# S4D decoder layer on one core: the mode weights moved to VectorE, a third table buffer, another order of the head, and score banks taken two at a time

**Profile.** How to read it: one execution, slowest core, us unless ns; L and a number is a source line. 1 busy time by engine, 2 the same in 40 slices (tenths; PEclk the granted TensorE clock), 3 DMA queues, 4 the chain that set the end, 5 groups by cost and what they waited for, 6 DMA issues and landing times.

```text
span 689.4 us, 9663 instructions
## 1 busy us (share of the span) xinstructions
PE 591.6 (86%) x3132; PEld 384.4 (56%) x3132; DVE 496.8 (72%) x1014; ACT 400.0 (58%) x556; POOL 318.9 (46%) x365
## 2 busy tenths in 40 slices
PE   5545987972669588999999999999999999899996
PEld 2235555751537364454776655578565478453585
DVE  7958963384537885897857879766879786678782
ACT  3872653320234255996573878773778774677760
POOL 0778473485332446452263632343725243744351
PEclk9776998995875677999999999999999999999999
DMA  8493301676160000000000000000000000000000
GB/s 243 168 345 137 101 2 48 174 200 108 12 275 30 0 1 0 1 0 0 2 1 0 17 10 8 1 1 0 10 15 1 8 2 1 8 17 8 0 9 23
DMA packets 19874, 34.26 MB, mean 50 GB/s; under 512 B 7280, under 2 KB 14193, under 8 KB 18353
## 3 DMA queue, kind: packets, MB, share of 16 engines
q1 hardware_dynamic: 15441, 29.46, 13.9%
q10 hardware_dynamic: 4384, 4.20, 2.0%
HBM read 21.94 MB, written 10.65 MB: 47 GB/s over the span
## 4 chain that ended last, share of the span: by engine, by line
PE 64%; DVE 18%; ACT 6%; issue 5%; POOL 5%; DMA 2%; DVEq 0%; ACTq 0%; POOLq 0%; SPq 0%
PE banks L797 20%; PE banks L887 8%; PE banks L892 8%; PE banks L842 4%; PE banks L864 3%; PE banks L819 3%; PE banks L854 3%; PE banks L742 3%; PE banks L687 3%; PE banks L677 2%; PE banks L828 2%; PE banks L713 2%; DVE arena L1520 2%; DVE stats L1429 2%; PE banks L879 2%
## 5 line engine op out<-in xcount | busy, mean ns | idle before, releaser
L1252 POOL TENSOR_TENSOR arena<-arena 128x1024 f32<-128x1024 f32 x64 | 125.8, 1965 | 156.7 <-ACT arena L1101 155.7
L797 PE MATMUL banks<-arena 128*128 128x512 f32 x384 | 174.6, 596 | 5.2 <-issue 3.6
L797 PEld LDWEIGHTS banks<-arena 128*128 128x128 f32 x384 | 69.8, 190 | 83.1 <-issue 76.5
L1101 ACT ACTIVATE arena<-arena 128x1024 f32<-128x1024 f32 x64 | 73.5, 1149 | 7.7 <-DVE arena L1518 3.2
L1103 ACT ACTIVATE arena<-arena 128x1024 f32<-128x1024 f32 x64 | 73.5, 1149 | 2.1
L1520 DVE SCALAR_TENSOR_TENSOR arena<-arena 128x1024 f32<-128x1024 f32 x48 | 63.8, 1330 | 1.7
L1225 POOL TENSOR_SCALAR arena<-mv 128x1 f32<-128x1 f32 (+1 forms) x40 | 14.1, 353 | 105.6 <-DVE mv L1430 104.2
L887 PE MATMUL banks<-arena 128*128 128x256 f32 x256 | 58.4, 381 | 2.5 <-DVE tok L1556 1.2
L991 ACT COPY arena<-banks 128x512 f32<-128x512 f32 (+1 forms) x64 | 34.1, 533 | 45.3 <-PE banks L789 29.4
L892 PE MATMUL banks<-arena 128*128 128x256 f32 x256 | 57.9, 379 | 0.0
L1005 ACT ACTIVATE tok<-tok,arena,rstd 128x256 f32<-128x256 f32 x48 | 27.9, 598 | 51.1 <-POOL arena L1230 50.2
(11 more groups left out here) (180 smaller groups left out, 1098.7 us busy)
## 6 DMA issues: line engine op xcount, KB each, us to landing
scr_x<-arena SPq DMA_DIRECT2D x16, 256.0 KB, 2.3
arena<-scr_x SPq DMA_DIRECT2D x2, 2048.0 KB, 13.6
scr_z<-arena ACTq DMA_DIRECT2D x14, 256.0 KB, 3.1
tok<-in_x SPq DMA_DIRECT2D x8, 256.0 KB, 5.2
arena<-scr_z SPq DMA_DIRECT2D x4, 512.0 KB
out<-tok SPq DMA_DIRECT2D x16, 128.0 KB, 1.7
arena<-scr_z SPq DMA_DIRECT2D x2, 640.0 KB
arena<-in_imat SPq DMA_DIRECT2D x1, 1152.0 KB, 5.3
```

Of the source, the lines that this page charges most:

```text
L797: ins = mm(bk[:, :], w[:, k, P * m:P * m + P], src[:, k, :], start=(k == 0), stop=(k == KC - 1))
L1101: fn(ebuf[m % 2], sxb[m % 2], ACT.Prelu, bias=negt[:, n % 2, h:h + 1], alpha=FAR).then_inc(s_ranked, 1)
L1252: tt(sxb[m % 2], sim[:, n % 2, h, 0:XR].unsqueeze(2).broadcast_to((P, XR, NKEYS)), sim[:, n % 2, FH + h, :].unsqueeze(1).broadcast_to((P, ...
```

**Old kernel.**

- time, median of 3: 693.21 us
- profiled execution: time, span: 691.13 us, 689.4 us
- busy: PE, DVE, ACT, POOL: 591.6, 496.8, 400.0, 318.9 us
- PE busy in 0-60, 60-120, 120-180, 180-260 us: 33.8, 47.7, 41.7, 56.4 us
- PE busy in 300-400, 400-500, 500-600 us: 98.6, 98.7, 98.2 us
- chain of waits, whole span: PE 64%, DVE 18%, ACT 6%, issue 5%, POOL 5%, DMA 2%
- first DVE operation: 2.88 us
- both halves of the phases done (DVE): 22.3 us
- the two inverses done (DVE); weights (POOL): 28.2 us; 28.3 to 41.2 us
- tables of group 0 (DVE) begin: 45.3 us
- last `conv` matmul ends: 183.5 us

**Reference program.**

```python
def _s4d_kernel(log_A_real, A_imag, C_re, C_im, log_dt, length):   # H = 256 channels, N = 64 modes
    A = -jnp.exp(log_A_real) + 1j * A_imag
    dtA = jnp.exp(log_dt)[:, None] * A
    Ct = (C_re + 1j * C_im) * (jnp.exp(dtA) - 1.0) / A             # the mode weights
    V = jnp.exp(dtA[:, :, None] * jnp.arange(length)[None, None, :])
    return 2.0 * jnp.real(jnp.einsum('hn,hnl->hl', Ct, V))         # the taps
...
y = jnp.fft.irfft(jnp.fft.rfft(x, n=n, axis=1) * Kf.T[None], n=n, axis=1)[:, :length]
r = x + y + x * D                                                  # then two norms: x1
...
attn = jax.nn.softmax(jnp.einsum('bhqd,bhkd->bhqk', qh, kh) * scale, axis=-1)
out = jnp.einsum('bhqk,bhkd->bhqd', attn, vh) ... @ Wo.T + bo      # then a norm: x2
...
sx, sy = top_k(q1 @ keys1, 8), top_k(q2 @ keys2, 8)                # 64 keys a side, 4 heads
w = silu(x2 . down_embed[idx]) * softmax(top_k(sx + sy, 8))
out = w @ up_embed[idx] + (silu(x2 @ Wg + bg) * (x2 @ Wu + bu)) @ Wd + bd
```

**Modification.** VectorE works out the mode weights itself, with half of their intermediate values in two PSUM banks; the context matmuls, which write those banks, wait for that. The second half of the phases is multiplied and rounded on GpSimd. The small activations come after the second x evacuation instead of the fourth, in another order, and the first set of base sines after the sixth instead of the seventh. The tables get a third buffer, which lies on the memory of two attention weights and of the row constants, so these are loaded later. The x spectra, the first tap transforms and the skip terms take other places among the groups, and the value blocks of the attention are built after the first norms instead of at the end of the head. The score maxima and the shifted scores of two banks are taken by one operation each instead of two.

```diff
...
 HC = D // 2
 HALF_GROUPS = NGRP // 2
 ZRING = 8
-SHIFT_X = 6
+SHIFT_SMALL, SHIFT_X = 1, 5
+RINGP = 3
 HALF = 32
 RAD, OCT = 4, 8
 QUAD = 4
...
-         "taps": (0.982,), "x_second": (3.4, 4.05, 4.1, 4.15, 4.2, 5.4, 6.4, 7.4, 7.45), "skip": (0.99,),
-         "k_first": (4.5, 0.01, 8.52, 0.1),
-         "x_bias": (11.0, 0.1), "values": (11.5,),
+         "taps": (0.982,), "x_second": (0.99, 0.991, 1.99, 1.991, 2.99, 3.5, 4.99, 6.99, 7.5), "skip": (3.99, 8.25),
+         "k_first": (5.99, 0.001, 8.52, 0.1),
+         "x_bias": (11.0, 0.1), "values": (-1.0,),
...
         for k, kind in enumerate(("ln", "dev0", "residual", "dev1", "norm1")):
             steps.append((PLACE["ln"][q] + PLACE["ln_steps"][k], (kind, q)))
     steps.append((2.0, ("halve", 0)))
+    steps.append((PLACE["values"][0], ("values", 0)))
     queries(-1, 0)
     for h in range(2):
         put(-1, "score", 0, h, j=h)
...
 def head():
     steps = []
-    steps.append((PLACE["values"][0], ("values", 0)))
     for g in range(NGRP):
         for kind in ("tables", "taps"):
             steps.append((g + PLACE[kind][0], (kind, g)))
...
     for k in range(FREQ):
         steps.append((PLACE["x_second"][k], ("x_second", k)))
     for hf in range(2):
-        steps.append((HALF_GROUPS * (hf + 1) - 1 + PLACE["skip"][0], ("skip", hf)))
+        steps.append((PLACE["skip"][hf], ("skip", hf)))
         for g in range(4):
             steps.append((PLACE["k_first"][2 * hf] + PLACE["k_first"][2 * hf + 1] * g, ("k_first", 4 * hf + g)))
         for kind in ("k_second", "spectra", "inverse"):
...
-        wq = sb("wq", [P, KC, D])
-        wo = sb("wo", [P, KC, D])
+        wqo = sb("wqo", [P, 2, KC, D])
+        wq, wo = wqo[:, 0], wqo[:, 1]
...
+        power.append([v.rearrange("p (c f a) -> p c f a", c=2, f=CH) for v in (
+            wqo[:, :, :, :].rearrange("p w k n -> p (w k n)"),
+            rows[:, :, :].rearrange("p i n -> p (i n)")[:, 0:2 * CH * HALF])])
...
-        mode_sin, half_sin, half_tanh, mode_exp = (part(n, o_par + 12 * NF + NF * i, NF) for i, n in enumerate(
-            ("mode_sin", "half_sin", "half_tanh", "mode_exp")))
+        weight_re, weight_im, half_sin, mode_exp = (part(n, o_par + 12 * NF + NF * i, NF) for i, n in enumerate(
+            ("weight_re", "weight_im", "half_sin", "mode_exp")))
+        mode_sin, half_tanh = (bank[4][:, NF * i:NF * i + NF] for i in range(2))
...
                 for h in range(2):
                     sp.dma_start(scr_x[q % QUAD, q // QUAD, h].rearrange("s r n -> (s r) n"),
                                  cA[:, h, q, :]).then_inc(s_xaw, 16)
-            for dst, n in ((rows[:, :, :], "rows"), (head_mask[:, :], "head_mask"), (value_mask, "value_mask")):
-                sp.dma_start(dst, t[n]).then_inc(s_rows, 16)
             sp.dma_start(fmat, t["fmat"]).then_inc(s_mat, 16)
             sp.wait_ge(s_xaw, 16 * 2 * NQ)
             sp.wait_ge(s_cm, 4)
...
                                  s_xb[h], 16)
             sp.wait_ge(s_weights, 1)
             sp.dma_start(ftap, t["ftap"]).then_inc(s_ftap, 16)
-            for dst, n in ((fai, "fai"), (wq[:, :, :], "wq"), (wo[:, :, :], "wo"), (ident[:, :], "ident")):
+            for dst, n in ((fai, "fai"), (ident[:, :], "ident")):
                 sp.dma_start(dst, t[n]).then_inc(s_late, 16)
             for hf in range(2):
                 if hf:
                     sp.wait_ge(s_tab, HALF_GROUPS)
                     sp.dma_start(imat, t["imat"]).then_inc(s_imat, 16)
+                    sp.wait_ge(s_ktm, max(g for g in range(NGRP) if g % RINGP == 2) + 1)
+                    for dst, n in ((wq, "wq"), (wo, "wo")):
+                        sp.dma_start(dst, t[n]).then_inc(s_late, 16)
+                    for dst, n in ((rows[:, :, :], "rows"), (head_mask[:, :], "head_mask"), (value_mask, "value_mask")):
+                        sp.dma_start(dst, t[n]).then_inc(s_rows, 16)
                 sp.wait_ge(s_kdone, hf + 1)
                 if hf:
                     sp.wait_ge(s_ka, 4)
...
             pe.wait_ge(s_ctx, 16 * 4)
+            pe.wait_ge(s_weights, 1)
...
-                v, u = power[g % 2]
+                v, u = power[g % RINGP]
...
                 act.wait_ge(s_xa, i + 1)
                 nc.scalar.copy(cA[:, i % 2, i // 2, :], bank[i % 4][:, :]).then_inc(s_xae, 1)
                 own.done(s_xae)
-                if i == 3:
+                if i == SHIFT_SMALL:
                     act.wait_ge(s_small_ready, 1)
+                    fn(half_tanh, rates[:, 0, :], ACT.Tanh, scale=0.5).then_inc(s_small_act, 1)
+                    own.done(s_small_act)
+                    fn(mode_exp, rates[:, 0, :], ACT.Exp).then_inc(s_small_act, 1)
+                    own.done(s_small_act)
                     fn(mode_sin, turns[:, 0, :], ACT.Sin, scale=-TWO_PI).then_inc(s_small_act, 1)
                     own.done(s_small_act)
                     fn(half_sin, turns[:, 0, :], ACT.Sin, scale=-TWO_PI / 2).then_inc(s_small_act, 1)
-                    own.done(s_small_act)
-                    fn(half_tanh, rates[:, 0, :], ACT.Tanh, scale=0.5).then_inc(s_small_act, 1)
-                    own.done(s_small_act)
-                    fn(mode_exp, rates[:, 0, :], ACT.Exp).then_inc(s_small_act, 1)
                     own.done(s_small_act)
                 if i == SHIFT_X:
                     sines(0)
...
                 f = slice(NF // 2 * hf, NF // 2 * hf + NF // 2)
                 full = (P, 2, NF // 2, RAD + OCT)
                 st = steps[:, RAD + OCT:3 * (RAD + OCT)].rearrange("p (t a) -> p t a", t=2).unsqueeze(2).broadcast_to(full)
-                pool.wait_ge(s_phase, hf + 1)
+                pool.wait_ge(s_phase, 1)
                 tt(growth[hf], rates[:, 0:1, f].unsqueeze(3).broadcast_to(full), st, ALU.mult).then_inc(s_growth, 1)
                 own.done(s_growth)
-            def mode_numerators():
...
-            def mode_weights():
...
+            def second_phase():
+
+                f = slice(NF // 2, NF)
+                pool.wait_ge(s_phase, 1)
+                for i, (lo, hi) in enumerate(((0, RAD), (RAD, RAD + OCT))):
+                    full = (P, 2, NF // 2, hi - lo)
+                    own.link(tt(phase[1][:, :, :, lo:hi], reduced[:, 2 * i:2 * i + 2, f].unsqueeze(3).broadcast_to(full),
+                                steps[:, lo:hi].unsqueeze(1).unsqueeze(1).broadcast_to(full), ALU.mult))
+                nc.gpsimd.tensor_scalar(cosine[1], phase[1], MAGIC, None, ALU.add).then_inc(s_turned, 1)
+                own.done(s_turned)
             pool.wait_ge(s_ssm, 64)
             own.link(nc.gpsimd.tensor_scalar(skip[:, :], skip[:, :], 1.0, None, ALU.add))
-            mode_numerators()
             decay_steps(0)
-            mode_weights()
+            second_phase()
             decay_steps(1)
             for kind, n in order(HEAD, "pool"):
                 if kind == "tables":
-                    v, u = power[n % 2]
+                    v, u = power[n % RINGP]
                     pool.wait_ge(s_uterm, n + 1)
                     tt(u, u, u_terms[n % 2], ALU.subtract).then_inc(s_utab, 1)
                     own.done(s_utab)
                     pool.wait_ge(s_vterm, n + 1)
                     tt(v, v, v_terms[n % 2], ALU.subtract).then_inc(s_tab, 1)
                     own.done(s_tab)
-                elif kind == "values":
-                    values()
                 elif kind == "skip":
                     skip_terms(n)
                 elif kind == "spectra":
...
-                if kind == "halve":
+                if kind == "values":
+                    values()
+                elif kind == "halve":
...
             link(ts(whole_turns, reduced, MAGIC, None, ALU.add))
             link(stt(reduced, whole_turns, MAGIC, reduced, ALU.subtract, ALU.subtract))
-            def inverses():
-
-                squares, other = work_b[:, 1, :], work_b[:, 0, :]
+            def mode_weights():
+
+                squares, other, real, over = (bank[5][:, NF * i:NF * i + NF] for i in range(4))
+                im, htanh, square, half = (bank[4][:, NF * i:NF * i + NF] for i in range(4))
+                re, ta, tb, tc, td = work_a[:, 0, :], work_a[:, 1, :], work_b[:, 0, :], work_b[:, 1, :], work_c[:, 0, :]
                 link(tt(squares, are, are, ALU.mult))
-                link(tt(other, aim, aim, ALU.mult))
-                link(tt(squares, squares, other, ALU.add))
+                link(tt(tb, aim, aim, ALU.mult))
+                link(tt(squares, squares, tb, ALU.add))
                 link(V.reciprocal(squares, squares))
                 dve.wait_ge(s_small_act, 4)
-                link(ts(work_a[:, 0, :], half_tanh, -1.0, 1.0, ALU.mult, ALU.add))
-                V.reciprocal(work_a[:, 0, :], work_a[:, 0, :]).then_inc(s_inverses, 1)
-                own.done(s_inverses)
-
+                link(ts(re, htanh, -1.0, 1.0, ALU.mult, ALU.add))
+                link(V.reciprocal(re, re))
```

(79 more changed lines are left out.)

**Predicted.** The prediction took a serial start to bound the kernel: mode weights passing from VectorE to GpSimd delay powers and first taps. 10 + 4 + 2.5, about 16 us off 693.2, gave 677 us, range 669 to 687.

**Effect.** Faster: a run takes 2.4% less time than it did.

| | before | changed |
|---|---|---|
| median of 4 runs | 693.13 us | 676.86 us (673.18 to 678.09) |
| ratio of the two | | 0.9758, 95% interval 0.9716 to 0.9799 |
| profiled execution: time, span | 691.13, 689.4 us | 673.18, 671.4 us |

The kernel is faster by 16.3 us. A later run of the same kernel, on a chip where the kernel before took 691.85 us, had a median of 675.59 us, ratio 0.9791 (0.9717 to 0.9865), and a span of 673.9 us. Its profile lies nearer the median, and positions are compared with it wherever it matters.

A forecast was written before the change was run, and what follows sets the result against it.

The forecast's parts named there:

- 10 us at the last taps: Head up to 106.4 us: weights on VectorE start the first table about 9 us earlier, bringing the last taps 10 us forward.
- 4 us for the value blocks: GpSimd before the first norms: building value blocks later frees 6 us, 4 counted, as the convolution holds TensorE until 183.5 us.
- 2.5 us for the scores: Attention alone: paired 0.478 us score operations become one of about 0.8, saving 0.4 us per half, 2 to 3 us in all.
- the stage of transforms keeping its length: The tail of transforms between 111 and 155 us was to keep its length.
- takes out most of VectorE's short waits: Tables in the head: a third buffer removes most of VectorE's short waits for taps; no separate size given.
- The other side: TensorE stands at x spectra lacking data; last taps 9 us later against 6.5 us from the rest: 696 us; slower 0.05.

**Why the prediction was right in its time, and where its steps missed.**

The forecast was 677 us and the median 676.9 us, from 693.1 us before. The sum was 10 us at the last taps, 4 us for the value blocks and 2.5 us for the scores, with the stage of transforms keeping its length. Its terms did not come out alike.

- **The main cause of the gain is that the attention starts earlier, because three separate waits on the path to it have become shorter: for the value blocks, for the second skip term and for the mode weights.** Undone one at a time and read at the fourth attention projection, where the changed kernel is 15.5 us ahead, moving the value blocks is worth 5.1 us, giving GpSimd the spectra before the second skip term 4.2 us, moving the mode weights to VectorE 3.7 us (5.3 us when the spectra begin), and sharing score operations 2.5 us (2.1 us of them after the spectra begin). The other order of x spectra and tap transforms costs 4.5 us, and the third buffer is worth 0.1 us. The single effects add up to 11.1 us. Part of the missing 4.4 us is in the attention stage, where the same work took 58.2 to 61.5 us in different runs: read where each part acts (at the first spectra, from the first convolution matmul to the first score, from there to the fourth projection), the effects add up to 13.7 us of the 16.2 us that these stages gained. The rest comes from parts acting together or from differences between executions, which these runs do not tell apart. As ratios to the kernel before, where the changed kernel had 0.9758 and 0.9791 in two runs: 0.9862 with the value blocks put back (680.5 us), 0.9857 with the weights (679.3 us), 0.9839 with the scores (678.2 us), 0.9829 with the skip term (676.9 us; the kernel before took 689.3 us on the chip of these four), and 0.9703 with the order of x spectra and tap transforms (671.3 us).
- **"10 us at the last taps": missed, it was 3.7 us.** This is the step of the prediction that failed, for two reasons. First, the tables were to begin near 37 us, called 9 us earlier (8.3 by its own numbers), and began at 39.8 us, 5.5 us earlier. The weights were to end near 28 us and ended at 29.3, with one product of theirs at 2.78 us beside GpSimd where its likes took 0.29; the centring of the second phase (its rounded value is subtracted) was to be done near 30 us and was at 32.3, as it took 2.9 us beside GpSimd where that of the first phase took 1.8; and the powers took 7.5 us where the step from 30 to 37 left 7. The forecast did not follow from the trace of before either: there the powers took 9.1 us in two pieces, 5.1 while GpSimd was still at the weights and 4.0 behind them, and 9.1 us behind a start near 30 us end near 39 us, not 37. Second, TensorE does not follow VectorE all the way. In the changed kernel it stands 7.95 us before the taps of group 4 with nothing to do (2.6 us of it because GpSimd waits for a first skip term until 74.0 us before it takes up those tables), does those taps in 3.94 us at a granted clock of 0.50, and later puts 7.2 us of tap transforms in front of ready taps. With the old order of x spectra and tap transforms, and all else of the change kept, the last taps came at 99.0 us instead of 102.7 and the kernel took 671.3 us, 0.970 of before.
- **The third buffer "takes out most of VectorE's short waits": it does, and no gain in time is seen.** With two buffers VectorE waited 4.8 us before three groups and with three not at all, but with two the last taps came only 0.8 us later and the time was the same (675.66 against 675.59 us side by side). What VectorE gains ends at GpSimd: it stands for the first skip term until 74 us in both cases, so it took up the tables of group 4 only 0.6 us earlier with three buffers, though VectorE began them 3.1 us earlier. Whether the buffer would be worth something with the old order of x spectra, where that term is done at 69 us, was not tried.
- **The skip term was left out of the prediction.** Its place in GpSimd's order was a number in the diff that the sum did not take up. Before, GpSimd stood until 111.2 us for the evacuation of the last taps, to add one row of 1x128 (0.44 us), while the first products of the spectra had been ready since 107.5 us. With only this term put back, the spectra began at 108.2 us instead of 103.9, with the last taps unmoved. This 4.3 us filled most of the gap that the taps had left: together, the stage of transforms began 7.8 us earlier.
- **The stage of transforms keeps its length: nearly.** From the first spectra to the start of the last inverse matmuls it took 42.7 us before and 43.8 and 45.5 us in the two runs of the changed kernel, where TensorE stands 2.9 and 2.7 us before the tap transforms of the second half; up to the first convolution matmul it took 57.5 us before and 58.5 and 58.2 us. So 0.7 to 1.0 us are lost there.
- **The value blocks: right in kind, 5.1 us instead of 4 at the fourth projection and 6.4 us at the first score.** I held the last matmuls of the convolution to be the limit. They were not: TensorE has the first transposes ahead of its last 8 convolution matmuls in its order, and with the value blocks back at the end of GpSimd's head it stood 5.11 us for the norm.
- **The scores: right in kind, at the lower edge in size, with a slip in the sum.** A half of a tile's scores was to save 0.4 us, but two pairs of 478 ns against two operations of 799 ns are 0.31 us, as measured. 2 to 3 us were forecast for the stage of attention alone; with separate operations it took 1.8 us longer from the first score to the fourth projection and 2.1 us longer from the first spectra. From the fourth projection to the end the kernel takes 425.9 us with shared and 426.2 us with separate operations, although VectorE is relieved of 0.31 us in each of 32 halves.
- **The other side, 696 us by TensorE standing at x spectra whose data has not landed: did not occur.** TensorE ran the first x spectra at 51.2 us, right behind the first taps. But the suspicion of the order was sound: it costs 4.5 us at the fourth projection, by an idle TensorE at group 4 and not by missing data.

So the time was met by luck in the sum. Stage by stage the changed kernel gained 3.7 us at the last taps (10 forecast), 4.1 us between them and the spectra (nothing forecast), lost 0.7 us up to the convolution (nothing), gained 6.2 us from there to the first score (4) and 2.2 us from there to the fourth projection (2.5): 15.5 us against 16.5.

**What to carry to other kernels.**

When a chain moves from a slow engine to a fast one, subtract from the gain what the fast engine used to do in the meantime: here 11.9 us of earlier weights became 5.5 us of earlier tables. In an in-order queue a tiny operation with a late input holds all that stands behind it: look for long idle times in front of short operations (0.44 us after 7.4 us of waiting, with work ready behind it for 3.7 us), and move the operation behind what is ready. An order that gives TensorE its filler work early leaves it idle at the next forced pause of the producer; keep the filler for that pause.

**What the runs showed of the hardware.**

Two operations of VectorE grew while GpSimd worked beside them. The product of two 128x128 operands in SBUF took 2.78 us beside GpSimd's 2.85 us product and ended 0.14 us after it (in the kernel before, such a product took 2.86 us beside one of 2.82 us); its likes with one operand in PSUM took 0.29 us, also while GpSimd worked (29.02 us, L1318, beside a GpSimd product of 2.8 us from 27.8 us). The centring of 128x1536, both inputs in SBUF, took 1.76 us for the first phase alone and 2.91 us for the second, beside that product. The Trainium skill, page "SBUF — State Buffer", section "SBUF: two separate sides", says that VectorE and GpSimd share a pair of SBUF ports as an exclusive lock, which a VectorE operation with two SBUF inputs contends for with a GpSimd operation that reads SBUF; whichever starts first holds it for the whole instruction, and the other fully blocks. This trace agrees: VectorE began 0.21 us after GpSimd and took 2.78 us, against 0.29 us. The weights keep one operand of most operations in PSUM, and their 25 operations passed in 12 us beside a busy GpSimd; no run put these operands back into SBUF, so that this is the reason is inferred from the rows.

A rounding addition of 128x1536 took 4.20 us on GpSimd (from 23.54 us) where VectorE did it in 0.96 us; half a phase on GpSimd cost 7.3 us there to save 2.9 us on VectorE. It ended at 27.7 us, before VectorE wanted it at 29.3 us, so VectorE did not wait for it. But it moved GpSimd's next product to 27.8 to 30.6 us, beside which the centring took 2.91 us instead of 1.76.
